# Low parts of experts 1 and 2 ahead of the scatters and the row table, and attention stores issued by SyncE

**Trace summary.** One profiled execution on the slowest core, in us unless ns is written; L12 is line 12 of the kernel. 1 busy time (PEld: TensorE's weight loads), 2 busy tenths in 40 slices (PEclk: granted clock), 3 DMA queues, 4 the chain that ended last, 5 costly groups with the idle time before them and its releaser, 6 DMA issues.

```text
span 454.2 us, 7405 instructions
## 1 busy us (share of the span) xinstructions
PE 361.1 (79%) x2257; PEld 291.2 (64%) x2258; DVE 221.8 (49%) x428; ACT 171.1 (38%) x293; POOL 152.7 (34%) x66
## 2 busy tenths in 40 slices
PE   4468749956974897873899994779997999979982
PEld 4236537635753765653787883668886888868872
DVE  0342654693667349351263360445366354654444
ACT  0322342734324433243442230454453464452330
POOL 0020040452002200200017818881857563971052
PEclk9797957955995696595999999799999999989998
DMA  8991000051000100403212343883638827560044
GB/s 222 360 375 43 1 1 0 2 185 67 9 0 22 52 12 21 156 6 113 73 36 71 83 31 99 296 286 130 215 137 295 283 83 258 186 229 23 23 148 146
DMA packets 33714, 54.23 MB, mean 119 GB/s; under 512 B 3687, under 2 KB 26121, under 8 KB 33698
## 3 DMA queue, kind: packets, MB, share of 16 engines
q1 hardware_dynamic: 27514, 44.74, 30.1%
q0 software_dynamic: 3232, 5.50, 4.7%
q10 hardware_dynamic: 2952, 3.79, 2.5%
HBM read 42.51 MB, written 10.34 MB: 116 GB/s over the span
## 4 chain that ended last, share of the span: by engine, by line
PE 45%; DVE 13%; DMA 11%; POOL 10%; ACT 8%; issue 8%; ACTq 2%; SPq 1%; POOLq 0%; DVEq 0%
PE pS L493 24%; PE pV L493 13%; POOL w_parts L443 4%; DMA raw<-in_W 4%; POOL xs L465 4%; PE pT L493 4%; DMA pt<-in_x 3%; ACT xn L779 3%; DVE pr L1131 3%; DMA row_d<-rows_sb 3%; PE pT L711 2%; ACTq L864 2%; POOL yg L483 2%; PE pT L522 1%; DVE l_nmrs L1038 1%
## 5 line engine op out<-in xcount | busy, mean ns | idle before, releaser
L443 POOL TENSOR_TENSOR w_parts<-raw,w_parts 128x2048 f32 (+1 forms) x20 | 100.9, 5067 | 66.0 <-ACT w_parts L797 66.0
L493 PE MATMUL pS<-w_parts,xT_hi 128*128 (+1 forms) x352 | 102.7, 415 | 16.8 <-DVE xT_lo L1061 16.8
L493 PEld LDWEIGHTS pS<-w_parts,xT_hi 128*128 128x128 f32 x352 | 66.7, 199 | 30.4 <-issue 17.9
L493 PE MATMUL pV<-w_parts,hT_hi 128*128 (+1 forms) x352 | 67.0, 288 | 2.5 <-DVE hT_lo L1073 2.5
L888 ACT ACTIVATE gl<-pS 128x512 f32<-128x512 f32 x44 | 26.2, 596 | 88.8 <-PE pS L493 88.8
L493 PE MATMUL pS<-w_parts,xT_lo 128*128 (+1 forms) x176 | 56.5, 403 | 0.0
L493 PEld LDWEIGHTS pV<-w_parts,hT_hi 128*128 128x128 f32 x352 | 53.5, 188 | 3.2 <-issue 1.8
L1068 DVE TENSOR_TENSOR hid<-pS,gl 128x512 f32<-128x512 f32 x44 | 30.2, 686 | 43.7 <-ACT gl L888 43.5
L797 ACT ACTIVATE w_parts<-raw 128x2048 f32 (+1 forms) x20 | 38.2, 1914 | 30.8 <-DMA raw<-in_W 24.4
L493 PE MATMUL pV<-w_parts,hT_lo 128*128 (+1 forms) x176 | 49.1, 279 | 0.0
L1073 DVE TENSOR_TENSOR hT_lo<-pT,hT_hi 128x512 fp32r<-128x512 f32 x44 | 30.1, 686 | 31.1 <-ACT hT_hi L970 29.6
(11 more groups left out here) (151 smaller groups left out, 531.6 us busy)
## 6 DMA issues: line engine op xcount, KB each, us to landing
raw<-in_W SPq DMA_DIRECT2D x24, 1024.0 KB, 5.0
ys<-y_sb SPq DMA_DIRECT2D x20, 128.0 KB, 2.1
xr<-xs SPq DMA_DIRECT2D x19, 128.0 KB, 3.1
raw<-in_w1s SPq DMA_DIRECT2D x2, 1024.0 KB, 10.4
raw<-in_w2s SPq DMA_DIRECT2D x2, 1024.0 KB, 10.1
raw<-in_w3s SPq DMA_DIRECT2D x2, 1024.0 KB, 13.7
xs<-zero POOLq DMA_DIRECT2D x1, 2048.0 KB, 8.9
pt<-in_x SPq DMA_DIRECT2D x4, 432.0 KB, 13.3
```

Of the source, the lines that this page charges most:

```text
L443: pool.tensor_tensor(lo, raw[m][:, :], hi.bitcast(F32), ALU.subtract).then_inc(s["w12_lo"], 1)
L493: return pe.matmul(o, l, r, start=start, stop=stop)
```

**Timings so far.**

- median of three runs: 459.25 us
- profiled execution: 456.18 us, span 454.2 us
- mean granted TensorE clock: 0.86 of full speed
- busy: PE, DVE, ACT, POOL: 79%, 49%, 38%, 34%
- chain that ended last: PE 45%, DVE 13%, DMA 11%, POOL 10%, ACT 8%, issue 8%, ACTq 2%
- high parts of expert 1 start on ScalarE: 222.69 and 227.13 us
- rows of the tokens known (VectorE): 236.64 us
- first and last scatter issue: 237.12 and 259.04 us

**Reference program.**

```
h = concat(tok(x), txt)
h = h + attn(layernorm(h))
n = layernorm(h)
y = geglu(n, w1s, w2s, w3s)                  # shared expert, all tokens
e = argmax(n @ Wg)
h = h + y + geglu(n, W1[e], W2[e], W3[e])    # geglu: gelu(x@w1) * (x@w2) @ w3
```

**Patch.** The stores of the attention groups are issued by SyncE, in a loop over the groups, between the first two raw loads of expert 1 and the third; each waits for its own group's semaphore. ScalarE issues them no more. On GpSimd the low parts of expert 1 stand ahead of the wait for the rows and the scatters, those of expert 2 between the store of the row table and the wait for it; the loop begins at expert 3.

```diff
@@ SyncE
-            for m in range(3):
-                load_weights(1, m)
+            def store_group(g):
+                sp.wait_ge(s["h2_ok"], g + 1)
+                hrows = hs[0:T, :].rearrange("(b t) d -> t b d", t=S)
+                sp.dma_start(hrows[:, bass.ds(g * GB, GB), :], h2[:, :, :]).then_inc(s["h2_st"], 16)
+                sp.wait_ge(s["xn2_ok"], g + 1)
+                sp.dma_start(tokens[:, bass.ds(g * GB, GB), :], xn2[:, :, :]).then_inc(s["xn2_st"], 16)
+                sp.dma_start(h[0:S, bass.ds(g * GB, GB), :], xn2[:, :, :]).then_inc(s["xn2_cp"], 16)
+
+            load_weights(1, 0)
+            load_weights(1, 1)
+            with sp.Fori(0, NG) as g:
+                store_group(g)
+            load_weights(1, 2)
@@ GpSimd
+            lower(1, 0, 1 % RING)
+            lower(1, 1, 1 % RING)
             pool.wait_ge(s["rows_ok"], 1)
...
             pool.dma_start(row_d[0:T, :].rearrange("(b t) o -> t (b o)", t=S), rows_sb[0:S, 1, :],
                            allow_slow_non_contiguous=True).then_inc(s["row_st"], 16)
+            lower(2, 0, 2 % RING)
+            lower(2, 1, 2 % RING)
             pool.wait_ge(s["row_st"], 16)
...
-            with pool.Fori(1, AGAIN + 1) as k:
+            with pool.Fori(3, AGAIN + 1) as k:
@@ ScalarE, y5(g), behind the norm
-                hrows = hs[0:T, :].rearrange("(b t) d -> t b d", t=S)
-                act.dma_start(hrows[:, bass.ds(g * GB, GB), :], h2[:, :, :]).then_inc(s["h2_st"], 16)
-                act.wait_ge(s["xn2_ok"], g + 1)
-                act.dma_start(tokens[:, bass.ds(g * GB, GB), :], xn2[:, :, :]).then_inc(s["xn2_st"], 16)
-                act.dma_start(h[0:S, bass.ds(g * GB, GB), :], xn2[:, :, :]).then_inc(s["xn2_cp"], 16)
```

**Predicted.** Two waits were taken to bound the kernel: ScalarE's issue of the attention stores and the handover to the routed experts. 459.25 - 7.5 - 8 + 1 = 444.75, predicted as 444.5 us, between 438 and 452.

**After the run.** The kernel now needs 2.8% less time.

The changed kernel takes 445.97 us (median of four runs, 445.86 to 448.32) against 458.73 us (four runs) before: a ratio of 0.972, with a 95% interval of 0.9668 to 0.9772, so 12.8 us less. The profiled run of the changed kernel is its slowest, 448.32 us with a span of 446.4 us, and the profiled run before, 456.18 us, is faster than the four timed ones; the difference between the two spans is therefore smaller (7.8 us) than the medians say, and the traces are read stage by stage.

A forecast was written before the change was run, and what follows sets the result against it.

The forecast's parts named there:

- The attention stores: ScalarE's three stores per attention group, issued by SyncE instead: about 7.5 us less over loop steps and last group.
- it keeps the queue busy: Attention groups: the last of ScalarE's three stores holds its queue, so the next group's statistics stood 3.09 us behind the issue.
- The handover: Start of routed experts: expert 2's load leaves near 268 us, lands at 273 instead of 282.8; 8 us less.
- later experts only shift: Routed experts behind the handover: they keep their own chain of split, subtract and load, which only shifts.
- The reason given for it: Handover: expert 1's low parts, made right behind its high parts, let expert 2's load go out near 268 us.
- The 1 us against it: Routing: low parts now run beside its arithmetic, where VectorE steps beside GpSimd can be slow; about 1 us more.
- The way to the other side: Low parts hold VectorE's routing and hidden products, delaying scatters 11.3 us; attention gain vanishes: 462 us; slower by over 1%: 0.04.

**Why the prediction was right.**

The forecast was 444.5 us, by two gains of 7.5 and 8 us less 1 us; 445.97 us was measured. The main cause is two waits that ended, of nearly equal worth. GpSimd now makes the low parts of expert 1 before it waits for the row table, so SyncE no longer waits for them to load expert 2's weights, and TensorE's stall at the handover to the routed experts fell from 8.45 to 0.30 us: with this alone the kernel took 450.85 us against 457.5 us, 6.7 us less. And ScalarE no longer issues the attention stores, on which its next instructions waited 3 us each: with this alone the kernel took 450.09 us, 7.4 us less. The mechanism was right in both; the terms inside the first were not, and that its sum fits so closely is in part luck.

1. **The attention stores, 7.5 us.** Foreseen were 2.2 us in each of two loop steps and 2.7 us in the last group (7.1 us, taken as 7.5). Measured are 7.4 us alone, with an interval from 4.0 to 9.1 us; the trace of that run has the last logits 6.0 us earlier. The last group gained about 3 us. In the loop steps the statistics did gain the 2.2 us, because the idle time in front of them went from 3.09 us behind the issue to 0.87 us behind VectorE. But ScalarE's norm behind them started only 1.0 and 1.6 us sooner (counted from the group's first statistics on ScalarE), 2.6 us in place of 4.4. In the first of the two it waited for VectorE's next step, on four elements per row, which went from 0.16 to 1.92 us: it ran beside GpSimd's sum of rows and bias, which the earlier store of h2 now starts earlier, and ended within 0.03 us of its end. This step took 1.2 to 2.2 us in all five traces in which SyncE issues the store of h2, and 0.16 us in the three in which ScalarE does; with the third store alone moved the norm started 1.6 us sooner in both loop steps. What the prediction held against the last store, that it keeps the queue busy, is only half the matter too: with it alone moved the last group's gain was lost, since the next DMA on the queue took 4.05 us in its place, and the kernel took 456.08 us. Leaving only the store of h2 on ScalarE, which would keep VectorE's step out of GpSimd's way, was not run.
2. **The handover, 8 us.** Right in mechanism. The load that ScalarE waits for left behind the end of expert 1's first low part before (278.0 us); in the changed kernel it leaves at 265.9 us, and ScalarE splits it at 272.1 instead of 282.8 us. The changed kernel is 2.6 us ahead there, so on the old clock this is 268.5 and 274.7 us, against 268 and 273 us foreseen. With the low parts alone moved the load left 8.2 us earlier and the stall was 1.45 us. In that trace the gelu that ScalarE makes behind the split came 7.0 us sooner after the one before it, and the half tile behind the stall (start of its matmuls to the start of its gelu) took 3.1 instead of 4.5 us, since before it ran partly at the lower clock (granted clock 0.65 over the 4.5 us). The prediction said that later experts only shift; they lost about 1 us: from that gelu to the third one behind it went 18.3 us against 17.2 us before. At its next wait for the split of a tile's rows TensorE stood 2.25 us, and in the changed kernel 2.18 us, instead of 1.01 us, because VectorE's copy for expert 2's w3 now stands beside GpSimd's low parts of expert 2 for longer: it took 3.9 us in both and 2.64 us before. In seven of the eight traces the two go together, from a copy of 2.03 us with a wait of 0.43 us to 4.16 us with 2.25 us.
3. **The reason given for it, that the low parts must follow their high parts, was narrower than the truth.** Behind the scatters, but ahead of the wait for the row store, they serve as well: 443.98 us, when VectorE's split of w3 is moved out of their way. What cost the time before was the wait for the row store in front of them. They end at 229.2 us in the changed kernel and the load leaves only at 265.9 us, right behind the store that stands ahead of it in SyncE's program, so they have time to spare. Expert 2's half of the change gives nothing: put back into the loop, the kernel took 444.66 us.
4. **The 1 us against it.** Right in kind: the prediction set it against low parts that run beside the routing arithmetic. One step of the routing, the scan over tokens and experts, took 1.10 us beside GpSimd and 0.41 us without, and TensorE's next wait grew from 1.75 to 2.44 us. A price that was not foreseen came on top in some runs: in the profiled run TensorE came out of this wait at the lower clock. The windows around it, before (238 to 243 us) and after (235 to 240 us), with busy times of TensorE, its weight loads, VectorE, ScalarE and GpSimd, the granted clock, the DMA share and GB/s:

```profile
238.00:243.00 5.00, 3.45 (x18) 2.92 (x19) 2.49 (x9) 0.84 (x2) 3.82 (x4) 1.00 0.26 68
```

```profile
235.00:240.00 5.00, 4.41 (x14) 3.56 (x15) 1.64 (x4) 0.00 (x0) 4.09 (x4) 0.66 0.20 47
```

   A granted clock of 1.00 is 2.4 GHz; 0.66 is a stretch partly at 1.2 GHz, and four matmuls took 2.05 us instead of 1.17 us. In the three traces with GpSimd beside the routing the half tile behind the wait took 4.42, 4.23 and 3.04 us (start of its matmuls to the start of its gelu); in the five others, 3.04 us in each. So the wait cost 0.7 us in all three and up to 1.4 us more through the clock in two. Why the clock fell in two of them and not in the third isn't shown.
5. **The way to the other side, that GpSimd's operations hold VectorE until the scatters are late,** was a real mechanism with the wrong place. In the change it cost the 0.7 us of point 4, since the low parts end near the start of the routing, and it is the hold on VectorE of points 1 and 2. With the low parts behind the scatters they met VectorE's copy for w3, which took 9.62 instead of 1.22 us, and the kernel took 452.9 us, 8.9 us more than with that copy one tile later. The Trainium skill, "SBUF — State Buffer", section "Who interferes with whom", says that GpSimd and VectorE share one pair of SBUF ports, that copies in a fast mode and operations with two SBUF inputs can need it, and that the later one waits in full. This trace agrees (1.22 against 9.62 us), and goes further: the copy began inside the first of two GpSimd operations and was held through both.

Left open: the two parts alone give 6.7 and 7.4 us, 14.1 us in sum, and together 12.8 us; with intervals of 2.3 and 2.6 us the 1.3 us between them isn't resolved.

**What to carry to other kernels.**

A long wait in an engine's instruction stream also delays the independent work behind it; look at what that work releases on other engines, and put it ahead of the wait only where no other engine needs the same resource: the same two operations were worth 6.7 us in one place, and in another they held a VectorE copy and cost 8.9 us. DMAs belong on a queue whose engine has nothing to do next; when one of a burst is moved, look at what comes behind the ones that stay, since here the next DMA on the queue took 4.05 us. A store that leaves earlier also starts what waits for it earlier: ask what that is and what it will then stand beside. Where a chain already waits for another engine (expert 2's low parts behind ScalarE), moving it up gives nothing.

**What the runs showed of the hardware.**

The third DMA in a short row on ScalarE's queue took 2.5 to 2.7 us to issue when it was the store into h (four groups), and 4.05 us when it was a 128 KB row load (one case), against 0.25 to 0.5 us for the two ahead of it; the same row load alone took 0.33 us. On SyncE, where the first of the three stores goes out some microseconds earlier, the third took 0.77 to 0.89 us. Long issues remained, but on SyncE: behind the last group's stores and a weight load, SyncE's two loads of the rows h2 took 4.53 and 3.88 us to issue, against 0.37 and 0.69 us before, in time in which SyncE had no other work. The issues of the last group before, on ScalarE, and after, on SyncE:

```profile
205.69 0.26 ACTq L861 DMA_DIRECT2D hs<-h  x1
...
207.69 0.26 ACTq L863 DMA_DIRECT2D xs<-xn  x1
207.98 2.69 ACTq L864 DMA_DIRECT2D h<-xn  x1
```

```profile
200.37 0.26 SPq L360 DMA_DIRECT2D hs<-h  x1
204.97 0.25 SPq L362 DMA_DIRECT2D xs<-xn  x1
205.38 0.77 SPq L363 DMA_DIRECT2D h<-xn  x1
```

What the queue waits for, no run here shows.

A VectorE copy of 128 x 2048 elements that starts beside two GpSimd operations in a row wasn't let in between them: it took 9.62 us, against 1.22 us without them. A VectorE step of 69 x 4 elements that started beside a GpSimd sum over 69 x 1024 elements took 1.23 to 2.17 us in the two loop steps of five traces and ended within 0.03 us of the sum's end; in the three others, where it did not stand beside the sum, it took 0.16 us.
